# Square roots of the gate stage on GpSimd instead of ScalarE, and two additions with them

## The chip, the cores and the metric

One core of a Trainium2 chip. The metric is the device time of one execution in microseconds. The engines are TensorE (PE, its weight loads PEld), VectorE (DVE), ScalarE (ACT), GpSimd (POOL) and SyncE (SP, here the queue that issues most DMAs). Each runs its own list of instructions in order and waits for the others on semaphores.

## The reference, cut to what matters

The program computes two transformer layers on 4096 rows of 128 numbers. The change lies in the gate of the second layer's attention: for each row and head there are four branches (short FIR, long FIR, delta rule, direct value) of 32 numbers. Their statistics and the row go through a small network that gives four mixing weights, and the mix is normed by its mean square.

```python
def _stats(x):
    mean = jnp.mean(x, -1, keepdims=True)
    var = jnp.var(x, -1, keepdims=True)
    am = jnp.mean(jnp.abs(x), -1, keepdims=True)
    l2 = jnp.linalg.norm(x, axis=-1, keepdims=True)
    return jnp.concatenate([mean, var, am, l2], -1)
...
logits = jax.nn.gelu(gin @ gW1 + gb1, approximate=False) @ gW2 + gb2
logits = logits / jnp.exp(log_temp)[None, None]
probs = jax.nn.softmax(logits, -1)
...
o = probs[..., 0:1] * local_short + probs[..., 1:2] * local_long + probs[..., 2:3] * delta_out + probs[..., 3:4] * v_direct
o = o + jax.nn.sigmoid(conv_res_logit)[None, None, :, None] * local_short
o = o + alpha_id[None, None, :, None] * id_val
o = o * jax.lax.rsqrt(jnp.mean(o * o, -1, keepdims=True) + 1e-05) * o_norm_w
return o.reshape(b, l, NH * DV) @ Wo
```

After it come a residual sum with a layer norm and the choice of one expert of eight for each row, whose rows are scattered into the experts' regions.

## The kernel before

The program is a sequence of stages with a barrier of all engines between them. `gate_stage` is the last but one; the experts of the second layer follow it. It works on NG = 8 groups of 512 rows (GT = 4 tiles of 128). A group has 16 row-and-head columns per partition, so X, the four branches, is 128 x (4 x 16 x 32) = 128x2048, its per-branch statistics are 128x64 (`ssq`, the sums of squares), and the mean squares of the mix 128x16 (`ms`).

The stage is a software pipeline. In round n the statistics and the network of group n+1 run, the mixing and norm of group n, and the layer norm, choice and scatter of groups n-1 and n-2. The order on each engine is written by hand:

- VectorE, round n: subtract the maximum of the logits (`lg`, L2326); `statistics(n+1)` (L2259 `ssq`, L2260 sums, L2261 absolute sums, L2263 `msq`, L2265 variance); `sum_stats(n-1)`; softmax; `mix` (L2341, 128x2048), `half` (L2344, 128x1024), `osum` (L2345, 128x512), `o` (L2350); `best(n-1)`; `ms` (L2354); `choose(n-1)`; `on` (L2360), which waits for the deviation `rms`; `dispatch(n-1)`.
- ScalarE, round n: softmax Exp; `norms(n+1)` (L2134 Ln, L2138 Exp: the L2 norms of the branches, as exp(0.5 ln x)); `statistics(n+1)` (L2148, `sT`); `norm(n-1)` (L2173, `xo`), which waits for `shift` from GpSimd; `gelu(n+1)` (L2155) behind a table load; the square of `o` (L2204); `logits(n+1)` (L2161, `lgT`); a table load for Ln and Exp (L2207); `mixed_deviation(n)` (L2142 Ln, L2144 Exp: `rms`); `oc` (L2212); `square(n+2)` (L2127, `xc`, the squares of X).
- TensorE, round n: identity branch; `hidden_state(n+1)`; `hidden_statistics(n+1)`, which transposes the statistics once they and the norms are there; `logits(n+1)`; the transposes of `on`; `count(n-1)`; the projection.
- GpSimd, round n: `deviations(n-1)` (L2073, L2074, a power over 128x4 at L2067, `shift` at L2078 and L2079); `pick_sums(n-1)`; `scatter(n-2)` (a power over 128x4, two small ones, four indirect DMAs at L2096).
- SyncE loads X of group n+2 when `mix` of group n is done.

Powers on GpSimd are `tensor_tensor` with `ALU.pow` and a broadcast column of exponents (`powers`).

Of the kernel before, what the change touches and what calls it, by code (L numbers as in the profile page):

```python
# [22 lines left out]
P = 128  # L23
# [3 lines left out]
GT = 4  # L27
# [1778 lines left out]
def gate_stage(nc, sem, d_rows, l_rows, v_rows, s_rows, xT_rows, w, consts, route):  # L1806
# [13 lines left out]
    with ctx:  # L1820
# [24 lines left out]
        powers = sb("powers", [P, 2])  # L1845
        tiny = sb("tiny", [P, 2])
        lnq = sb("lnq", [P, NA, TH])
# [69 lines left out]
        s_lnq, s_lms, s_sq, s_s0, s_ssq, s_msq, s_l2, s_st = s("square_logarithms"), s("mixed_logarithms"), s("squared"), s("sums"), s("square_sums"), s("mean_squares"), s("norms"), s("stats")  # L1917
        s_stp, s_sT, s_h, s_hid = s("stats_transposed"), s("stats_copied"), s("hidden"), s("gelu")
        s_lt, s_lgT, s_lp, s_sh, s_ex = s("logits"), s("logits_scaled"), s("logits_by_row"), s("logits_shifted"), s("exps")
        s_id, s_mix, s_o, s_o2 = s("identity_branch"), s("mixed"), s("mixed_all"), s("mixed_squared")  # L1920
# [132 lines left out]
        @block.gpsimd  # L2053
        def _(pool):
            op = nc.gpsimd
            own = Steps(s_pool)

            def then(ins):

                pool.wait_ge(s_pool, own.mark(ins))  # L2060

            for a, value in ((stt[:], 0.0), (tiny[:, 0:1], 1e-30), (tiny[:, 1:2], 32.0 * LN_EPS), (powers[:, 0:1], -0.5), (powers[:, 1:2], -1.0), (c0[:, 0:2], 0.0),
                             (c1[:, 0:2], 0.0), (c2[:, 0:1], 0.0), (pad[:], 0.0), (base[0][:, 0:4], 0.0), (base[1][:, 0:4], 0.0)):
                op.memset(a, value).then_inc(s_set, 1)
            pool.wait_ge(s_set, 11)
            def power(out, base_of, k, width):
                return op.tensor_tensor(out, base_of, powers[:, k:k + 1].broadcast_to([P, width]), ALU.pow)  # L2067

            def deviations(n):
                b = n % 2  # L2070
                mean = mv[b][:, :, 0]
                pool.wait_ge(s_z, n + 1)
                then(op.tensor_scalar(vr[:], mv[b][:, :, 1], LN_EPS, None, ALU.add))  # L2073
                op.tensor_tensor(mg[b][:], mean.unsqueeze(2).broadcast_to([P, GT, NE]), gsum[:].unsqueeze(1).broadcast_to([P, GT, NE]),  # L2074
                                 ALU.mult).then_inc(s_rsv, 1)
                power(rsv[b][:], vr[:], 0, GT).then_inc(s_rsv, 1)
                pool.wait_ge(s_rsv, 2 * n + 2)
                then(op.tensor_tensor(shift[b][:], mean, rsv[b][:], ALU.mult))  # L2078
                op.tensor_scalar(shift[b][:], shift[b][:], -1.0, None, ALU.mult).then_inc(s_nb, 1)  # L2079

            def pick_sums(n):
                pool.wait_ge(s_pick, n + 1)
                then(op.tensor_tensor(c1[:, 2:], c0[:, 2:], c0[:, 1:1 + GT], ALU.add))
                op.tensor_tensor(c2[:, 1:], c1[:, 2:], c1[:, 0:GT], ALU.add).then_inc(s_pk, 1)

            def scatter(n):
                b = n % 2
                pool.wait_ge(s_se, n + 1)
                pool.wait_ge(s_xo, n + 1)
                power(xo[b][:, :, P + 1], se[:], 1, GT).then_inc(s_pr, 1)  # L2090
                op.tensor_copy(xo[b][:, :, P], tok[:]).then_inc(s_pr, 1)
                pool.wait_ge(s_pr, 2 * n + 2)
                then(op.tensor_scalar(tok[:], tok[:], float(GTOK), None, ALU.add))
                pool.wait_ge(s_slot, n + 1)
                for t in range(GT):
                    op.indirect_dma_start(route["regions"], bass.IndirectOffsetOnAxis(ap=seat[b][:, t:t + 1], axis=0),  # L2096
                                          xo[b][:, t, :], None).then_inc(s_scat[b], 16)

            pool.wait_ge(s_w, NW)
            then(op.tensor_copy(tok[:], C["token"][:, 0:GT]))  # L2100
            pool.wait_ge(s_wgc, 2)
            for n in range(NG):
                if n:
                    deviations(n - 1)
                    pick_sums(n - 1)
                if n >= 2:
                    scatter(n - 2)
            deviations(NG - 1)
            scatter(NG - 2)
            pick_sums(NG - 1)  # L2110
            scatter(NG - 1)
            for b in range(2):
                pool.wait_ge(s_scat[b], 64 * (NG // 2))

        @block.scalar
        def _(act):
# [11 lines left out]

            st4 = stt[:].rearrange("p j (a k) -> p a j k", k=4)[:, 0:NA]

            def norms(m):

                act.wait_ge(s_ssq, m + 1)
                op(lnq[:], ssq[:], ACT.Ln, bias=tiny[:, 0:1]).then_inc(s_lnq, 1)  # L2134
                act.wait_ge(s_lnq, m + 1)
                if m:
                    act.wait_ge(s_stp, m)
                op(st4[:, :, :, 3], lnq[:], ACT.Exp, scale=0.5).then_inc(s_l2, 1)  # L2138

# [49 lines left out]
            nc.scalar.preload_act_table_set("natural_log_exp_and_others")  # L2189
            square(1)  # L2190
            for n in range(NG):
                act.wait_ge(s_sh, n + 1)
# [20 lines left out]
                if n + 2 < NG:  # L2213
                    square(n + 2)
# [5 lines left out]
        def _(dve):  # L2220
# [8 lines left out]
            dve.wait_ge(s_set, 11)  # L2229
# [20 lines left out]
            def statistics(m):  # L2250
# [70 lines left out]
            for n in range(NG):  # L2321
# [195 lines left out]
```

## Time and profile before

| | us |
|---|---|
| median of 3 runs | 1421.6 |
| lowest and highest | 1410.85, 1422.29 |
| the profiled execution | 1421.6 |
| its span | 1419.8 |

| engine | busy us | share of the span |
|---|---|---|
| PE | 970.2 | 68% |
| PEld | 719.2 | 51% |
| DVE | 790.9 | 56% |
| ACT | 595.1 | 42% |
| POOL | 432.1 | 30% |

The profile is that of one execution. The span runs from the first to the last instruction; the device time lies 1.8 us above it. An engine's idle time costs only where something waits for that engine, so for one stage of many the timeline of that stage is what has to be read.

### The profile page before, as it was taken

The page shows a single profiled execution, that of the slowest core. Times are in us where ns is not written, and L with a number is a line of the kernel's source. Part 1 is how long each engine was busy: PE and PEld are TensorE (multiplying, and loading weights), DVE is VectorE, ACT ScalarE, POOL GpSimd, SP SyncE. Part 2 cuts the span into 40 slices and gives each one's busy share as a digit, 9 for nine tenths or more (in the row PEclk, how much of TensorE's full clock was granted, in tenths as well). Part 3 has the DMA queues.
Part 4 walks back from the last instruction along what each step waited for, and adds up shares of the span by engine and source line. Part 5 has one row for each costly group of instructions (what it writes and reads, how often), then busy time and mean ns, then how long its engine had stood idle before and what let it go on. Part 6 is the DMA issues. An engine that isn't in the chain of part 4 may idle for free. (4 is left out here: it accounts for less than half of the span.)

```text
span 1419.8 us, 34740 instructions
## 1 busy us (share of the span) xinstructions
PE 970.2 (68%) x12845; PEld 719.2 (51%) x12846; DVE 790.9 (56%) x2301; ACT 595.1 (42%) x1168; POOL 432.1 (30%) x525
## 2 busy tenths in 40 slices
PE   5776886797662999935565749488737566541996
PEld 2454554555551999922232337477714344330885
DVE  3655775767533555525878749421127657752665
ACT  1444444444530555525666642211133444331664
POOL 0111123311342444425434200100000243443676
PEclk7888987888755999965767769666556657765998
DMA  3112212221521222222232130511171211101110
GB/s 99 33 38 48 59 50 57 68 48 39 158 67 53 62 59 57 57 65 59 68 82 73 46 91 3 69 19 19 25 236 38 67 49 56 37 16 40 51 52 27
DMA packets 159862, 83.14 MB, mean 59 GB/s; under 512 B 63731, under 2 KB 149721, under 8 KB 159600
## 3 DMA queue, kind: packets, MB, share of 16 engines
q1 hardware_dynamic: 153072, 68.57, 19.1%
q0 software_dynamic: 6656, 12.70, 2.7%
q8 instruction: 94, 1.54, 0.5%
q14 instruction: 40, 0.33, 0.1%
HBM read 52.66 MB, written 29.61 MB: 58 GB/s over the span
## 5 line engine op out<-in xcount | busy, mean ns | idle before, releaser
L1065 ACT ACTIVATE bx_h<-bx_up,bx_cur 128x128 f32<-128x128 f32 x288 | 82.3, 369 | 101.9 <-PE bx_up L1036 101.9
L570 POOL TENSOR_TENSOR a_vx<-a_vx,a_con 128x2048 f32<-128x2048 f32 x8 | 36.2, 4523 | 283.4 <-DMA a_vx<-lion_values 283.4
L649 ACT ACTIVATE a_at<-a_scores 128x1024 f32<-128x1024 f32 x64 | 65.3, 1021 | 112.6 <-PE a_scores L500 112.5
L495 PE MATMUL a_scores<-a_rk,a_kx 32*128 32x128 f32 (+3 forms) x1024 | 64.3, 329 | 59.1 <-DVE a_at L841 56.2
L994 POOL DMA_INDIRECT chosen_b<-bx_ys,bx_to x72 | 74.6, 1036 | 90.8 <-DVE bx_ys L1108 89.4
L495 PEld LDWEIGHTS a_scores<-a_rk,a_kx 32*128 32x128 f32 x1024 | 48.3, 222 | 85.5 <-DVE a_at L841 70.0
L1036 PE MATMUL bx_up<-bx_xT,bx_cur 128*128 128x128 f32 x576 | 82.7, 288 | 2.1 <-DVE bx_cur L1081 1.0
L1018 PE MATMUL bx_down<-bk_w,bx_h 128*128 x576 | 81.9, 285 | 0.4 <-ACT bx_h L1065 0.4
L562 POOL DMA_INDIRECT regions_b<-a_xo,a_seat x64 | 63.7, 996 | 49.0 <-DVE a_seat L813 27.9
L1036 PEld LDWEIGHTS bx_up<-bx_xT,bx_cur 128*128 128x128 f32 x576 | 71.4, 195 | 10.6 <-DVE bx_cur L1081 3.5
L1018 PEld LDWEIGHTS bx_down<-bk_w,bx_h 128*128 128x128 f32 x576 | 69.9, 191 | 3.0 <-issue 0.6
L1282 PE MATMUL c_bank<-c_sq,c_con 128*128 128x512 f32 x32 | 30.2, 1098 | 55.1 <-DVE keep_attn L1446 45.9
L841 DVE COPY_PREDICATED a_at<-a_earlier,a_scores 128x256 f32<-128x256 uint32 x64 | 28.0, 438 | 67.6 <-ACT a_at L649 66.7
L1081 DVE TENSOR_SCALAR bx_cur<-bk_w 128x516 f32 x72 | 30.9, 429 | 57.2 <-issue 54.6
L500 PE MATMUL a_scores<-a_rk,a_kx 32*128 32x32 f32 (+3 forms) x1024 | 60.7, 310 | 2.0 <-issue 2.0
L1473 DVE SCALAR_TENSOR_TENSOR c_cv<-c_pad,c_taps,c_cv 128x512 f32<-128x512 f32 x72 | 60.9, 915 | 0.0
L2005 PE MATMUL g_small<-g_hid,g_gw 128*32 128x512 f32 x64 | 29.0, 1058 | 44.7 <-ACT g_hid L2155 44.7
L1274 PE MATMUL c_bank<-c_xT,c_wqkv 128*128 128x512 f32 x48 | 41.3, 1028 | 21.4 <-ACT c_xT L1375 21.4
L500 PEld LDWEIGHTS a_scores<-a_rk,a_kx 32*128 32x128 f32 x1024 | 49.7, 226 | 2.2 <-issue 2.2
L1744 POOL COPY r_kak<-keep_k 128x512 f32<-128x512 f32 x16 | 9.7, 616 | 128.0 <-POOLq L1518 76.5
L1036 PE MATMUL dx_up<-dx_xT,dx_cur 128*128 128x128 f32 x320 | 47.6, 294 | 1.2 <-ACT dx_cur L1054 0.3
L1054 ACT ACTIVATE dx_cur<-dk_w 128x516 f32 x40 | 25.3, 633 | 53.8 <-ACT dx_h L1065 26.6
(418 smaller groups left out, 2629.3 us busy)
## 6 DMA issues: line engine op xcount, KB each, us to landing
a_vx<-lion_values SPq DMA_DIRECT2D x32, 256.0 KB, 4.5
bx_xs<-regions_b SPq DMA_DIRECT2D x72, 65.0 KB, 1.8
bk_w<-in_b_w SPq DMA_DIRECT2D x16, 256.0 KB, 5.7
c_part<-chosen_b SPq DMA_DIRECT2D x16, 256.0 KB, 4.0
g_X<-rows SPq DMA_DIRECT2D x16, 256.0 KB, 3.7
dk_w<-in_d_w SPq DMA_DIRECT2D x16, 256.0 KB, 6.0
dx_xs<-regions_d SPq DMA_DIRECT2D x40, 65.0 KB, 1.8
a_xp<-in_a_xT SPq DMA_DIRECT2D x8, 256.0 KB, 5.3
```

The costliest lines, as they stand in the source:

```text
L495: mm(S4[:, g, o:o + P - 32 * q], kx[rows, 0, 4 * t + q].rearrange("p h j -> p (h j)"), rk[b][rows, 0, t * P + 32 * q:(t + 1) * P], start=T ...
L500: i = mm(S4[:, g, o + P - 32 * q:o + P + 32], kx[rows, 1, 4 * t + q].rearrange("p h j -> p (h j)"), rk[b][rows, 2, t * P:t * P + 32 * q + 32],
L562: nc.gpsimd.indirect_dma_start(route["regions"], bass.IndirectOffsetOnAxis(ap=seat[b][:, k, t:t + 1], axis=0), xo[b][k][:, t, :], None).th ...
L570: nc.gpsimd.tensor_tensor(vx[b][:], vx[b][:], C["vhead"].unsqueeze(1).broadcast_to([P, GTOK // 32, P]), ALU.mult).then_inc(s_vx, 1)
L649: op(at[m % 2][:], S4[:, :, 0:320].rearrange("p g (q k) -> p g q k", q=2)[:, :, :, 0:P], ACT.Copy).then_inc(s_ata, 1)
L994: nc.gpsimd.indirect_dma_start(dest, bass.IndirectOffsetOnAxis(ap=to[u][:, 0:1], axis=0), ys[u][:], None, bounds_check=dest.shape[0] - 1, ...
L1018: i = mm(BY[u % 2][:, 0:P], h[u % 2][:, f, :], w2[:, bass.ds(e, 1), f, :].rearrange("p e c -> p (e c)"), start=(f == 0), stop=(f == FC - 1))
L1036: i = mm(BU[u % 2][:, f * P:(f + 1) * P], cur[u % 2][:, f * P:(f + 1) * P], xT[u % 2][:], start=True, stop=True)
L1065: i = op(h[u % 2][:, f, :], BU[u % 2][:, f * P:(f + 1) * P], act_fn, bias=cur[u % 2][:, FC * P + f:FC * P + f + 1])
L1081: v.tensor_scalar(cur[u % 2][:], w1[:, bass.ds(e, 1), :].rearrange("p e c -> p (e c)"), 1.0, None, ALU.mult).then_inc(s_cur, 1)
L1274: mm(B[1 + k], wqkv[:, k, :], xT[:], start=True, stop=True).then_inc(s_p, 1)
L1473: ins = v.scalar_tensor_tensor(seqs(cv[k][j % 2][:]), pad[k][:, :, j:SEQ + j], taps[:, k, j:j + 1], seqs(cv[k][1 - j % 2][:]), ALU.mult, A ...
```

## The change

The Ln and Exp pairs on ScalarE that made the L2 norms and the deviation of the mix go, with their two semaphores, their tiles and the hand-placed loads of the table that holds both functions. GpSimd computes both as powers: `norms(m)` with exponent 0.5 over 128x64, `mixed_deviation(n)` with exponent -0.5 over 128x16 after an addition of epsilon. GpSimd also takes `half` and `osum` from VectorE (`mixed(n)`), with one semaphore each. Its order in round n becomes norms(n+1), deviations(n-1), mixed(n), mixed_deviation(n), pick_sums(n-1), scatter(n-2). On VectorE the sums over X move ahead of `ssq`, `best(n-1)` fills the place between `mix` and `o`, and `choose(n-1)` follows `o`. On ScalarE `square(n+1)` stands at the head of round n instead of `square(n+2)` at its end, which is the same place in the list but for the opening.

```diff
+            st4 = stt[:].rearrange("p j (a k) -> p a j k", k=4)[:, 0:NA]
...
+            def norms(m):
+                pool.wait_ge(s_ssq, m + 1)
+                if m:
+                    pool.wait_ge(s_stp, m)
+                op.tensor_tensor(st4[:, :, :, 3], ssq[:], powers[:, 0:1].unsqueeze(1).broadcast_to([P, NA, TH]), ALU.pow
+                                 ).then_inc(s_l2, 1)
...
+            def mixed(n):
+                pool.wait_ge(s_mix, n + 1)
+                op.tensor_tensor(half[:], mix[:, 0:2], mix[:, 2:4], ALU.add).then_inc(s_half, 1)
+                pool.wait_ge(s_half, n + 1)
+                if n:
+                    pool.wait_ge(s_o, n)
+                op.tensor_tensor(osum[:], half[:, 0], half[:, 1], ALU.add).then_inc(s_os, 1)
+
+            def mixed_deviation(n):
+                pool.wait_ge(s_ms, n + 1)
+                then(op.tensor_scalar(msp[:], ms[:], 32.0 * LN_EPS, None, ALU.add))
+                power(rms[:], msp[:], 1, TH).then_inc(s_rms, 1)
...
             pool.wait_ge(s_wgc, 2)
+            norms(0)
             for n in range(NG):
+                if n + 1 < NG:
+                    norms(n + 1)
                 if n:
                     deviations(n - 1)
+                mixed(n)
+                mixed_deviation(n)
+                if n:
                     pick_sums(n - 1)
                 if n >= 2:
                     scatter(n - 2)
...
-            def norms(m):
-
-                act.wait_ge(s_ssq, m + 1)
-                op(lnq[:], ssq[:], ACT.Ln, bias=tiny[:, 0:1]).then_inc(s_lnq, 1)
-                act.wait_ge(s_lnq, m + 1)
-                if m:
-                    act.wait_ge(s_stp, m)
-                op(st4[:, :, :, 3], lnq[:], ACT.Exp, scale=0.5).then_inc(s_l2, 1)
-
-            def mixed_deviation(n):
-                act.wait_ge(s_ms, n + 1)
-                op(msp[:], ms[:], ACT.Ln, bias=tiny[:, 1:2]).then_inc(s_lms, 1)
-                act.wait_ge(s_lms, n + 1)
-                op(rms[:], msp[:], ACT.Exp, scale=-0.5).then_inc(s_rms, 1)
...
-            act.wait_ge(s_set, 11)
-            nc.scalar.preload_act_table_set("natural_log_exp_and_others")
-            norms(0)
             statistics(0)
             gelu(0)
             act.wait_ge(s_pv, 1)
             logits(0)
-            nc.scalar.preload_act_table_set("natural_log_exp_and_others")
-            square(1)
             for n in range(NG):
+                if n + 1 < NG:
+                    square(n + 1)
                 act.wait_ge(s_sh, n + 1)
                 op(pr[:], lg[:], ACT.Exp).then_inc(s_ex, 1)
                 if n >= 2:
                     top_exps(n - 2)
                 if n + 1 < NG:
-                    norms(n + 1)
                     statistics(n + 1)
...
                 if n + 1 < NG:
                     logits(n + 1)
-                    nc.scalar.preload_act_table_set("natural_log_exp_and_others")
-                mixed_deviation(n)
                 act.wait_ge(s_ot, n + 1)
                 if n:
                     act.wait_ge(s_pj, n)
                 op(oc[:], I, ACT.Copy).then_inc(s_oc, 1)
-                if n + 2 < NG:
-                    square(n + 2)
...
+                v.tensor_reduce(st4[:, :, :, 0], X[b][:], AX_X, ALU.add).then_inc(s_s0, 1)
                 dve.wait_ge(s_sq, m + 1)
                 if m:
-                    dve.wait_ge(s_lnq, m)
+                    dve.wait_ge(s_l2, m)
                 v.tensor_reduce(ssq[:], xc[:], AX_X, ALU.add).then_inc(s_ssq, 1)
-                v.tensor_reduce(st4[:, :, :, 0], X[b][:], AX_X, ALU.add).then_inc(s_s0, 1)
...
+                if n:
+                    dve.wait_ge(s_half, n)
                 v.tensor_tensor(mix[:], X[n % 2][:], pr[:].rearrange("p j a -> p a j").unsqueeze(3).broadcast_to([P, NA, TH, 32]),
                                 ALU.mult).then_inc(s_mix, 1)
-                dve.wait_ge(s_mix, n + 1)
-                then(v.tensor_tensor(half[:], mix[:, 0:2], mix[:, 2:4], ALU.add))
-                then(v.tensor_tensor(osum[:], half[:, 0], half[:, 1], ALU.add))
+                if n:
+                    best(n - 1)
+                dve.wait_ge(s_os, n + 1)
                 dve.wait_ge(s_id, n + 1)
...
                 v.tensor_tensor(o[:], osum[:], I.rearrange("p (j c) -> p j c", c=32), ALU.add).then_inc(s_o, 1)
                 if n:
-                    best(n - 1)
+                    choose(n - 1)
                 dve.wait_ge(s_o2, n + 1)
                 v.tensor_reduce(ms[:], o2[:], AX_X, ALU.add).then_inc(s_ms, 1)
-                if n:
-                    choose(n - 1)
```

## Rows read from the trace of the kernel before

**Rows 1.** Windows view, gate stage: busy us of PE, PEld, DVE, ACT, POOL; clock

```profile
1031.00:1302.00 271.00, 145.03 (x549) 90.79 (x549) 156.78 (x436) 101.81 (x176) 82.31 (x124) 0.66 0.22 68
```

**Rows 2.** Timeline of DVE, one round: start, length (us), operation, [idle before]

```profile
1140.55 0.69 DVE L2360 TENSOR_TENSOR g_on<-g_o,g_rms 128x512 f32<-128x512 f32 x1 [3.04 <-ACT g_rms L2144]
...
1145.05 2.29 DVE L2259 TENSOR_REDUCE g_ssq<-g_xc 128x64 f32<-128x2048 f32 x1 [0.55 <-ACT g_xc L2127]
...
1151.94 0.27 DVE L2265 TENSOR_TENSOR g_stt<-g_ssq,g_msq 128x64 f32<-128x64 f32 x1
...
1164.25 0.69 DVE L2354 TENSOR_REDUCE g_ms<-g_o 128x16 f32<-128x512 f32 x1 [2.90 <-ACT g_o L2204]
...
1168.39 0.69 DVE L2360 TENSOR_TENSOR g_on<-g_o,g_rms 128x512 f32<-128x512 f32 x1 [3.04 <-ACT g_rms L2144]
```

**Rows 3.** Timeline of ACT, the same round

```profile
1153.35 0.60 ACT L2148 ACTIVATE g_sT<-g_small 128x512 f32<-128x512 f32 x1 [5.29 <-PE g_small L1995]
...
1158.39 1.51 ACT L2173 ACTIVATE g_xo<-g_sum,g_shift,g_rsv 128x128 f32<-128x128 f32 x4 [4.44 <-POOL g_shift L2079]
...
1159.91 1.28 ACT L2155 ACT_TABLE_LOAD   x1
...
1161.21 2.42 ACT L2155 ACTIVATE g_hid<-g_hidden,g_gb 128x512 f32<-128x512 f32 x4
...
1163.51 0.65 ACT L2204 ACTIVATE g_o<-g_o 128x512 f32<-128x512 f32 x1
...
1165.64 0.78 ACT L2161 ACTIVATE g_lgT<-g_small,g_itc 128x512 f32<-128x512 f32 x1 [1.49 <-PE g_small L2005]
...
1168.07 0.22 ACT L2144 ACTIVATE g_rms<-g_msp 128x16 f32<-128x16 f32 x1
```

**Rows 4.** View of the tile `on`: ns min/median/max, first and last start

```profile
L2360 DVE TENSOR_TENSOR g_on<-g_o,g_rms x8: 691/692/693, 1085.0 to 1269.3; 128x512 f32<-128x512 f32 x8
```

**Rows 5.** Timeline of the opening and of the last full round

```profile
1053.06 0.17 ACT L2181 ACTIVATE g_gsum<-g_small 128x8 f32<-128x8 f32 x1
...
1054.92 0.31 ACT L2138 ACTIVATE g_stt<-g_lnq 128x64 f32<-128x64 f32 x1
...
1065.66 0.22 DVE L2326 TENSOR_TENSOR g_lg<-g_small,g_mx 128x64 f32<-128x64 f32 x1
...
1251.52 0.69 DVE L2360 TENSOR_TENSOR g_on<-g_o,g_rms 128x512 f32<-128x512 f32 x1 [2.88 <-ACT g_rms L2144]
```

**Rows 6.** POOL groups by shape: count | busy us, mean ns | idle

```profile
L570 POOL TENSOR_TENSOR a_vx<-a_vx,a_con 128x2048 f32<-128x2048 f32 x8 | 36.2, 4523 | 283.4 <-DMA a_vx<-lion_values 283.4
...
L2096 POOL DMA_INDIRECT regions_d<-g_xo,g_seat x32 | 31.9, 997 | 11.2 <-issue 7.3 <-POOL g_tok L2093 3.9
...
L990 POOL TENSOR_TENSOR dx_rsv<-dx_vr,dx_power 128x1 f32<-128x1 f32 x40 | 22.8, 569 | 3.3
...
L1323 POOL TENSOR_TENSOR c_part<-c_part 128x512 f32<-128x512 f32 x8 | 12.1, 1509 | 0.6
...
L2067 POOL TENSOR_TENSOR g_rsv<-g_vr,g_powers 128x4 f32<-128x4 f32 x8 | 8.4, 1047 | 0.0
```

**Rows 7.** Timeline in an earlier stage, and that line's own view (min/median/max ns)

```profile
655.53 1.34 POOL L1321 TENSOR_TENSOR c_part<-c_part 128x512 f32<-128x512 f32 x1
...
655.68 1.75 DVE L1473 SCALAR_TENSOR_TENSOR c_cv<-c_pad,c_taps,c_cv 128x512 f32<-128x512 f32 x1
...
L1473 DVE SCALAR_TENSOR_TENSOR c_cv<-c_pad,c_taps,c_cv x72: 737/744/1750, 651.6 to 820.5; 128x512 f32<-128x512 f32 x72
```

**Rows 8.** Timeline of all engines where a power and `mix` overlap

```profile
1154.07 1.04 POOL L2067 TENSOR_TENSOR g_rsv<-g_vr,g_powers 128x4 f32<-128x4 f32 x1
...
1154.71 2.29 DVE L2341 TENSOR_TENSOR g_mix<-g_X,g_pr 128x2048 f32<-128x2048 f32 x1
...
1155.19 1.87 POOL L2078 TENSOR_TENSOR g_shift<-g_mv,g_rsv 128x4 f32<-128x4 f32 x1
```

**Rows 9.** Timeline of POOL after the last round

```profile
1279.56 0.24 POOL L2079 TENSOR_SCALAR g_shift<-g_shift 128x4 f32<-128x4 f32 x1
```

More of the change, by code:

```diff
@@ L1844, in gate_stage @@
         gsum = sb("gsum", [P, NE])
-        powers = sb("powers", [P, 2])
-        tiny = sb("tiny", [P, 2])
-        lnq = sb("lnq", [P, NA, TH])
+        powers = sb("powers", [P, 3])
         xT = [sb(f"xT{i}", [P, GTOK]) for i in range(3)]
@@ L1916, in gate_stage @@
         s_pa, s_pv, s_wg, s_wgc = s("parameters_scalar"), s("parameters_vector"), s("gate_products"), s("gate_products_copied")
-        s_lnq, s_lms, s_sq, s_s0, s_ssq, s_msq, s_l2, s_st = s("square_logarithms"), s("mixed_logarithms"), s("squared"), s("sums"), s("square_sums"), s("mean_squares"), s("norms"), s("stats")
+        s_sq, s_s0, s_ssq, s_msq, s_l2, s_st = s("squared"), s("sums"), s("square_sums"), s("mean_squares"), s("norms"), s("stats")
         s_stp, s_sT, s_h, s_hid = s("stats_transposed"), s("stats_copied"), s("hidden"), s("gelu")
         s_lt, s_lgT, s_lp, s_sh, s_ex = s("logits"), s("logits_scaled"), s("logits_by_row"), s("logits_shifted"), s("exps")
-        s_id, s_mix, s_o, s_o2 = s("identity_branch"), s("mixed"), s("mixed_all"), s("mixed_squared")
+        s_id, s_mix, s_half, s_os, s_o, s_o2 = s("identity_branch"), s("mixed"), s("mixed_pairs"), s("mixed_sum"), s("mixed_all"), s("mixed_squared")
         s_ms, s_rms, s_on, s_ot, s_oc, s_pj = s("mixed_mean_square"), s("mixed_deviation"), s("normed"), s("normed_transposed"), s("normed_copied"), s("projected")
@@ L2060, in then @@
                 pool.wait_ge(s_pool, own.mark(ins))
-            for a, value in ((stt[:], 0.0), (tiny[:, 0:1], 1e-30), (tiny[:, 1:2], 32.0 * LN_EPS), (powers[:, 0:1], -0.5), (powers[:, 1:2], -1.0), (c0[:, 0:2], 0.0),
+            for a, value in ((stt[:], 0.0), (powers[:, 0:1], 0.5), (powers[:, 1:2], -0.5), (powers[:, 2:3], -1.0), (c0[:, 0:2], 0.0),
                              (c1[:, 0:2], 0.0), (c2[:, 0:1], 0.0), (pad[:], 0.0), (base[0][:, 0:4], 0.0), (base[1][:, 0:4], 0.0)):
                 op.memset(a, value).then_inc(s_set, 1)
-            pool.wait_ge(s_set, 11)
+            pool.wait_ge(s_set, 10)
+            st4 = stt[:].rearrange("p j (a k) -> p a j k", k=4)[:, 0:NA]
             def power(out, base_of, k, width):
                 return op.tensor_tensor(out, base_of, powers[:, k:k + 1].broadcast_to([P, width]), ALU.pow)
+            def norms(m):
[4 more added lines that the diff above has]
+                                 ).then_inc(s_l2, 1)
             def deviations(n):
@@ L2075, in deviations @@
                                  ALU.mult).then_inc(s_rsv, 1)
-                power(rsv[b][:], vr[:], 0, GT).then_inc(s_rsv, 1)
+                power(rsv[b][:], vr[:], 1, GT).then_inc(s_rsv, 1)
                 pool.wait_ge(s_rsv, 2 * n + 2)
@@ L2089, in scatter @@
                 pool.wait_ge(s_xo, n + 1)
-                power(xo[b][:, :, P + 1], se[:], 1, GT).then_inc(s_pr, 1)
+                power(xo[b][:, :, P + 1], se[:], 2, GT).then_inc(s_pr, 1)
                 op.tensor_copy(xo[b][:, :, P], tok[:]).then_inc(s_pr, 1)
@@ L2127, in square @@
                 op(xc[:], X[m % 2][:], ACT.Square).then_inc(s_sq, 1)
-            st4 = stt[:].rearrange("p j (a k) -> p a j k", k=4)[:, 0:NA]
-            def norms(m):
-                act.wait_ge(s_ssq, m + 1)
-                op(lnq[:], ssq[:], ACT.Ln, bias=tiny[:, 0:1]).then_inc(s_lnq, 1)
-                act.wait_ge(s_lnq, m + 1)
-                if m:
-                    act.wait_ge(s_stp, m)
-                op(st4[:, :, :, 3], lnq[:], ACT.Exp, scale=0.5).then_inc(s_l2, 1)
-            def mixed_deviation(n):
-                act.wait_ge(s_ms, n + 1)
-                op(msp[:], ms[:], ACT.Ln, bias=tiny[:, 1:2]).then_inc(s_lms, 1)
-                act.wait_ge(s_lms, n + 1)
-                op(rms[:], msp[:], ACT.Exp, scale=-0.5).then_inc(s_rms, 1)
             def statistics(m):
@@ L2228, in _ @@
             dve.wait_ge(s_w, NW)
-            dve.wait_ge(s_set, 11)
+            dve.wait_ge(s_set, 10)
             dve.wait_ge(s_pa, 3)
```

## The prediction, made before the changed kernel was run

> **What bounds the kernel now.** I read the profile in this order: the windows view, to see how much of the time the changed stage holds; the timelines of VectorE and ScalarE over one round of that stage; the POOL groups by shape, for prices; then single moments where two engines want the same thing. The stage holds 271 of 1419.8 us and no engine is full in it: PE is busy 145 us, VectorE 157, ScalarE 102, POOL 82 [rows 1]. So it runs at the length of a loop of waits, and the loop has to be read, not the busy shares. Rounds are spaced by `on` (L2360): 1140.55 to 1168.39, so 27.84 us [rows 2]. Within a round, counted from the start of `on`: `lg` ends at 3.95 (`ssq` starts 0.55 of idle time later), `ssq` ends at 6.8, the variance column is done at 11.7, `sT` starts at 12.8, then ScalarE stands still until 17.8 for `shift` from POOL, does the norm (1.51), a table load (1.28), four GELUs (2.42) and the square of `o`, done at 23.6 [rows 2, 3]. `ms` (0.69) is ready at 24.4, but Ln and Exp run only after `lgT` (25.1 to 25.9) and a second table load, so `rms` is ready at 27.7 and `on` follows [rows 2, 3]. The first `on` is at 1085.0 and the last at 1269.3 [rows 4]: six rounds of 27.75 from there to 1251.52, and a last one of 17.8 without statistics of a next group [rows 4, 5].
>
> **The prices.** The change puts two powers on POOL that the kernel does not have: one over 128x64 (norms), one over 128x16 (mixed deviation). The only powers in the trace are 128x4 at 1047 ns and 128x1 at 569 ns [rows 6]. Three columns more cost 478 ns, 159 ns each. Bounds: if everything beyond the fourth column were free, both cost 1.04 us; if each column costs what the second to fourth cost, 0.57 + 63 x 0.159 = 10.6 us and 0.57 + 15 x 0.159 = 2.95 us. I take the upper ends: the two rows already show a cost that grows by the column, and nothing in them hints that it stops. The two additions that move to POOL: `half` (1024 columns) lies between 512 columns at 1.51 us and 2048 at 4.52 us [rows 6]; I take 2.5, and 1.4 for `osum` (512). On VectorE the last of them ended some 1.9 us after `mix` and hid nothing.
>
> **The shared way into memory.** POOL and VectorE hold each other up. A POOL addition of 1.34 us began at 655.53, and a VectorE instruction with two operands in SBUF, started at 655.68, took 1.75 us; the same line has a median of 0.74 elsewhere, so it got going about 0.2 us before POOL was done [rows 7]. The other way round, `shift` (128x4) took 1.87 us beside `mix` [rows 8] and its successor 0.24 us where VectorE was quiet [rows 9]. Against this, `mix` started 0.64 us into a 128x4 power and was not held: 2.29 us, its usual length [rows 8]. A power of four columns seems to have fetched its operands by then; one of 64 has sixteen times as many to fetch over ten microseconds. I take it that it holds VectorE's two-operand instructions until near its end, and keep "never holds" as the other bound.
>
> The Trainium skill (SBUF — State Buffer, Who interferes with whom) states that a VectorE instruction with two SBUF inputs and a GpSimd instruction that reads SBUF exclude each other, and that the first to start keeps the shared pair for its whole instruction. The pair at 655 us agrees but for the 0.2 us; the four-column power at 1154.07 does not [rows 7, 8]. By the page the new power would hold VectorE for all of its length, by the four-column row for none of it: 1485 against 1461 us below.
>
> **The change, part by part**, counted from `on` in a steady round. (a) The sum over X moves ahead of `ssq`. It hides the wait for the square (0.55 [rows 2]), but `ssq` now ends after two reductions, at 3.95 + 4.5 = 8.45. (b) The power starts at 8.5 on POOL if POOL is free: the scatter of the group before lies ahead of it, a 128x4 power, two small ones and four indirect DMAs at about 1.0 us plus gaps [rows 6], some 7 us from `on` + 0.6, so it is just done. The power ends at 19.1; Exp delivered the same column before the variance was done, at no cost. (c) Queued behind the power on POOL are deviations(n-1) and the mixing; queued behind VectorE's held `msq` are the variance, the sum statistics of the group before, the softmax and `mix`. `msq` goes at 19.1, the variance is done at 19.7. (d) As before, `sT` follows 1.1 later, at 20.8; the POOL power of deviations 1.9 later, 21.55 to 22.6; `mix` 2.5 later, 22.2 to 24.5 [rows 2, 3, 8]. `shift` waits for `mix` again, its successor is done at 24.9. (e) ScalarE then runs what it ran before: norm, table load, GELUs: 24.9 + 1.5 + 1.3 + 2.4 = 30.1. POOL's `half` and `osum` end at 24.9 + 2.5 + 1.4 = 28.8 and VectorE's `o` at 29.6, under cover of the GELUs; without that cover they would cost 2 us more than VectorE's did. (f) Square 30.75, `ms` 31.5, the small addition 0.3, the power 2.95: `rms` at 34.9. This part removes the wait for `lgT` and the table load before Ln, but gives the gain back: from the square's end to `rms` it took 4.1 us before and takes 4.15 now. The load itself does not vanish, it moves ahead of the softmax Exp, where VectorE's reductions hide it. Round: 34.95 instead of 27.84, +7.1.
>
> The other rounds. Opening: norms(0) waits for the copies at 1053.23 and the power ends at 1063.85, where Exp ended at 1055.23: +8.6, and +0.5 for the held variance [rows 5]. From `lg` (1065.88) to the first `on` it was 19.1; now 4.5 + 10.6 + 0.6 to the variance, 1.1 + 0.6 for `sT`, 1.25 to the table load, 1.3 + 2.4, but the mixing is later still (`mix` ends at 19.3, `o` at 24.0), so `on` at 28.75: +9.6. The second round gains 1.6 because there `ssq` had waited longer for its square, so it is +5.5. Five rounds at 7.1 are 35.5. The last, 17.8 before, has no large power: `mix` ends at 12.0, `shift` 12.4, `o` 17.1, square 17.75, `rms` 21.9, so +4.1. What follows it (scatter, sum statistics) is ordered as before: 0. Sum: 9.1 + 9.6 + 5.5 + 35.5 + 4.1 = 63.8 us. The profiled execution took 1421.6 us (span 1419.8), which is also the median of the three runs, so the forecast is 1421.6 + 63.8, **1485 us**.
>
> **The rivals.**
> *Never held.* Then `sT` starts at 20, `shift` is done at 21.2, the GELUs end at 26.5, `on` comes at 31.35: +3.5 a round. With 8.6 + 7.1 + 1.9 + 5 x 3.5 + 4.1 = 39 it is 1461 us. For it: the 128x4 power beside `mix`. Against it: the pair at 655.
> *A cheap power, and faster.* If 64 columns cost little more than four (1.04 us), the column of norms is ready before the variance, `shift` no longer waits behind VectorE's `half`, and `rms` loses the wait for `lgT`, the table load and two activations: `on` at 24.5, -3.3 a round, in all -0.9 - 0.7 - 5.0 - 5 x 3.3 + 2.2 = -21, so 1401 us. The deciding point: the sum holds 8 powers of each width, 8 x (63 + 15) = 624 columns beyond the first of each; it is zero where a column costs 0.159 - 63.8/624 = 0.057 us, so 4.1 us for 64 columns. Against it: it needs the price per column to fall to a third of what two rows show.
> *Half price.* At about 0.07 us a column (5 us and 1.6 us) the change adds some 8 us: 1430, not told from no change.
> *Dearer.* If `half` and `osum` meet VectorE's small two-operand instructions of best(n-1), or the scatter is not done when `ssq` ends, 1 to 3 us a round more: 1495 to 1505.
>
> **How the numbers follow.** Forecast (linear price, held) 0.50; never held 0.26; faster 0.08; half price 0.08; dearer 0.08. The low bound goes down to the unheld case with a price 10% under the line, 39 - 8 x 1.2 = 29, so 1450; the high bound allows the forecast 10% more, 64 + 10, and some of the dearer case: 1500. About 1% (14 us) is what this kernel can tell from no change; its three runs lie between 1410.85 and 1422.29. Faster 0.07, same 0.09, slower 0.84.
>
> **What would show it.** Right: POOL powers of some 10.6 us (128x64, eight) and 2.95 us (128x16, eight); `msq` or the wait before it stretched until the power ends; ScalarE idle before `sT` some 15 us a round; rounds of about 35 us, the last about 22. The table loads stay at two a round. Wrong: a 128x64 power under 5 us; a short `msq` with the power running, which means the unheld case; a change of time outside the stage.

## The result, and the profile after

The changed kernel takes 1455.26 us (median, 1450.02 to 1463.79) against 1417.92 us (1410.85 to 1422.29) for the kernel before in the same comparison. The ratio is 1.027, 95% interval 1.020 to 1.034: slower, by some 37 us. The forecast was 1485 us with a range of 1450 to 1500, so the sign and the range held, but the added time was forecast at 64 us and came out at 37. The case that came true is the rival "never held" (1461 us), to which 0.26 had been given; the number lies in the range only because the low end had been put at that case.

The prices first. These are the POOL groups by shape of the changed kernel; they answer to the powers of [rows 6] (count | busy us, mean ns | idle before).

```profile
L2073 POOL TENSOR_TENSOR g_stt<-g_ssq,g_powers 128x64 f32<-128x64 f32 x8 | 84.9, 10608 | 44.4 <-DVE g_ssq L2261 33.1 <-ACT g_gsum L2190 11.3
...
L2067 POOL TENSOR_TENSOR g_rms<-g_msp,g_powers 128x16 f32<-128x16 f32 x8 | 23.4, 2924 | 0.7
L2090 POOL TENSOR_TENSOR g_half<-g_mix 128x1024 f32<-128x1024 f32 x8 | 18.7, 2343 | 0.0
L2094 POOL TENSOR_TENSOR g_osum<-g_half 128x512 f32<-128x512 f32 x8 | 10.1, 1265 | 0.6
```

The 128x64 power takes 10.61 us and the 128x16 power 2.92 us, where the line through two rows had given 10.6 and 2.95. Now one full round of the changed kernel, VectorE first, then POOL and ScalarE (timelines: start us, us, operation, [idle before <-releaser]). It answers to [rows 2, 3, 8].

```profile
1157.72 0.69 DVE L2361 TENSOR_TENSOR g_on<-g_o,g_rms 128x512 f32<-128x512 f32 x1 [3.47 <-POOL g_rms L2067]
...
1163.68 2.27 DVE L2261 TENSOR_REDUCE g_ssq<-g_xc 128x64 f32<-128x2048 f32 x1
...
1168.07 0.27 DVE L2264 SCALAR_TENSOR_TENSOR g_msq<-g_stt 128x64 f32<-128x64 f32 x1
1168.37 0.27 DVE L2266 TENSOR_TENSOR g_stt<-g_ssq,g_msq 128x64 f32<-128x64 f32 x1
...
1171.14 2.29 DVE L2344 TENSOR_TENSOR g_mix<-g_X,g_pr 128x2048 f32<-128x2048 f32 x1
...
1189.10 0.69 DVE L2361 TENSOR_TENSOR g_on<-g_o,g_rms 128x512 f32<-128x512 f32 x1 [3.47 <-POOL g_rms L2067]
```

```profile
1166.04 10.62 POOL L2073 TENSOR_TENSOR g_stt<-g_ssq,g_powers 128x64 f32<-128x64 f32 x1 [0.62 <-DVE g_ssq L2261]
...
1178.67 0.24 POOL L2086 TENSOR_SCALAR g_shift<-g_shift 128x4 f32<-128x4 f32 x1
1178.89 2.33 POOL L2090 TENSOR_TENSOR g_half<-g_mix 128x1024 f32<-128x1024 f32 x1
1181.30 1.26 POOL L2094 TENSOR_TENSOR g_osum<-g_half 128x512 f32<-128x512 f32 x1
```

```profile
1177.88 0.60 ACT L2157 ACTIVATE g_sT<-g_small 128x512 f32<-128x512 f32 x1 [14.28 <-PE g_small L1993]
1178.95 1.50 ACT L2182 ACTIVATE g_xo<-g_sum,g_shift,g_rsv 128x128 f32<-128x128 f32 x4 [0.47 <-POOL g_shift L2086]
1180.68 1.28 ACT L2164 ACT_TABLE_LOAD   x1 [0.23 <-PE g_hidden L1998]
1181.98 2.42 ACT L2164 ACTIVATE g_hid<-g_hidden,g_gb 128x512 f32<-128x512 f32 x4
1184.27 0.64 ACT L2209 ACTIVATE g_o<-g_o 128x512 f32<-128x512 f32 x1
```

The round is 31.38 us. It is the shortest of the five full ones, whose mean is 31.5. `msq`, the variance and `mix` all run inside the power at 0.27, 0.27 and 2.29 us, the lengths they have elsewhere: nothing holds them. ScalarE stands still for 14.3 us before `sT`, because the power ends at 1176.66 and the transposes wait for its column. ScalarE's waits over five full rounds, before and after, say the same in total (engine, line <- awaited: us in total, times, longest). Before, from 1112.7 to 1251.5:

```profile
ACT g_sT L2148 <- PE g_small L1995: 25.0, 5, 5.3
ACT g_xo L2173 <- POOL g_shift L2079: 23.7, 5, 4.8
ACT g_lnq L2134 <- DVE g_ssq L2259: 11.3, 5, 2.3
ACT g_oc L2212 <- PE g_identity L2040: 9.8, 5, 2.0
```

After, from 1126 to 1284:

```profile
ACT g_sT L2157 <- PE g_small L1993: 71.9, 5, 14.5
ACT g_oc L2215 <- PE g_identity L2038: 19.1, 5, 4.0
...
ACT g_xo L2182 <- POOL g_shift L2086: 2.3, 5, 0.5
```

The wait for the statistics grows by 47 us and that for the transposes of `on` by 9; the wait for `ssq` (11.3) goes, and of that for `shift` (23.7) only 2.3 is left. That is 23.5 us more in all, less some 1 us a round for the activations that ScalarE no longer runs, near the 18.9 us by which the five rounds grew. ScalarE had already stood idle for 12 us a round in the first three of these waits, which is why 10.6 us of power cost less than 4 us a round.

Where the profiled time went, each stretch from `on` to `on` or from the stage's first ScalarE instruction (1043.02 before, 1036.08 after) to the first table load of the next stage (1309.18, 1345.37):

| stretch | before | after | difference | forecast case | never held |
|---|---|---|---|---|---|
| opening, to the first `on` | 42.0 | 60.5 | +18.5 | +18.7 | +15.7 |
| second round | 27.7 | 29.7 | +2.0 | +5.5 | +1.9 |
| five full rounds | 138.8 | 157.7 | +18.9 | +35.5 | +17.5 |
| last round | 17.8 | 21.6 | +3.9 | +4.1 | +4.1 |
| from the last `on` to the next stage | 39.9 | 39.7 | -0.2 | 0 | 0 |
| the stage | 266.2 | 309.3 | +43.1 | +63.8 | +39.2 |

The two profiled executions differ by 35.2 us, since the unchanged stages took 8 us less in the one after (6.9 of them ahead of this stage). Such differences come with the same code: over the experiments below, which change nothing ahead of this stage, it starts between 1027.15 (e6) and 1047.67 (e3).

### The profile page after: what moved, and what is told of

The parts are those of the page before. It is cut to its first block and busy times, and to the rows that moved or that the text cites. A ratio compares the mean times of both kernels' runs of the same rounds, so it can differ in the third digit from the quotient of the medians.

```text
span 1455.0 us, 34737 instructions
## 1 busy us (share of the span) xinstructions
PE 971.9 (67%) x12845; PEld 719.9 (49%) x12846; DVE 777.2 (53%) x2285; ACT 584.6 (40%) x1135; POOL 559.8 (38%) x564
## 3 DMA queue, kind: packets, MB, share of 16 engines
q1 hardware_dynamic: 153072, 68.57, 18.5%
## 5 line engine op out<-in xcount | busy, mean ns | idle before, releaser
L2073 POOL TENSOR_TENSOR g_stt<-g_ssq,g_powers 128x64 f32<-128x64 f32 x8 | 84.9, 10608 | 44.4 <-DVE g_ssq L2261 33.1
L562 POOL DMA_INDIRECT regions_b<-a_xo,a_seat x64 | 63.6, 994 | 48.8 <-DVE a_seat L813 27.7
L1993 PE MATMUL g_small<-g_con,g_stt 128*128 128x128 f32 x32 | 8.7, 426 | 68.2 <-issue 57.1
L2157 ACT ACTIVATE g_sT<-g_small 128x512 f32<-128x512 f32 x8 | 4.8, 597 | 111.0 <-PE g_small L1993 111.0
```

Source lines behind the costliest of these rows:

```text
L562: nc.gpsimd.indirect_dma_start(route["regions"], bass.IndirectOffsetOnAxis(ap=seat[b][:, k, t:t + 1], axis=0), xo[b][k][:, t, :], None).th ...
L2073: op.tensor_tensor(st4[:, :, :, 3], ssq[:], powers[:, 0:1].unsqueeze(1).broadcast_to([P, NA, TH]), ALU.pow).then_inc(s_l2, 1)
```

## The experiments

Each kernel is told by its edit against the changed kernel or the kernel before. The length of a round is the mean of the six from the first `on` to the seventh, the last round stands beside it, and the stage is measured in the profiled execution as above. Each group of experiments had its own runs of the kernel before: medians of 1420.9 us for e2, e3 and e7, 1416.8 for e5, e6 and e8, 1414.8 for e10. The ratios refer to these and are taken over all runs, not from the medians (e3 has 1.025 by its medians).

| kernel | median us | ratio to before (95%) | round us | last round us | stage us |
|---|---|---|---|---|---|
| before | 1417.9 | 1 | 27.75 | 17.8 | 266.2 |
| changed | 1455.3 | 1.027 (1.020 to 1.034) | 31.24 | 21.6 | 309.3 |
| e3 only the norms on GpSimd | 1455.9 | 1.020 (1.014 to 1.026) | 30.08 | 17.8 | 297.3 |
| e5 only the deviation | 1417.1 | 1.001 (0.998 to 1.003) | 27.88 | 20.0 | 269.3 |
| e6 only the additions | 1408.2 | 0.996 (0.992 to 1.000) | 26.83 | 19.0 | 264.4 |
| e2 changed, norms on ScalarE | 1410.8 | 0.992 (0.988 to 0.997) | 25.93 | 21.7 | 261.8 |
| e7 changed, half the columns | 1424.9 | 1.003 (1.000 to 1.005) | 27.55 | 21.7 | 276.5 |
| e8 `best` ahead of `mix` | 1406.8 | 0.992 (0.989 to 0.996) | 25.43 | 21.9 | 257.7 |
| e10 `shift` ahead of `mix` | 1398.7 | 0.988 (0.983 to 0.993) | 24.06 | 20.7 | 245.8 |

e1, e9 and e11 ran once each (1461.3, 1498.6 and 1477.2 us); they are there for their traces, not for their times.

### Which part costs: the norms back on ScalarE (e2), and alone on GpSimd (e3)

My theory now was that the latency of the 128x64 power is the loss and that the rest of the change gains. The rival: the additions, the deviation, or GpSimd's longer list.

```diff
 # e2, against the changed kernel
-            norms(0)
             for n in range(NG):
-                if n + 1 < NG:
-                    norms(n + 1)
...
+                act.wait_ge(s_ssq, m + 1)
+                op(lnq[:], ssq[:], ACT.Ln, bias=tiny[:, 0:1]).then_inc(s_lnq, 1)
+                act.wait_ge(s_lnq, m + 1)
+                if m:
+                    act.wait_ge(s_stp, m)
+                op(st4[:, :, :, 3], lnq[:], ACT.Exp, scale=0.5).then_inc(s_l2, 1)
```

> The changed kernel with only the norms back on ScalarE as Ln and Exp (and the table of both loaded behind the logits, off the path to rms). Theory A (the 10.6 us of the 128x64 power are the loss): rounds of about 26.4 us against 27.8 before and 31.4 changed, the last about 21.6, the time some 7 us under the kernel before, 1411. Theory B (the loss lies in the additions and the deviation of the mix that moved, or in GpSimd's longer list): rounds stay above 29 us and the time above 1435.

Measured: 1410.8 us, 0.992 of before; full rounds of 25.7 to 26.4 us (26.2 on average), the last 21.7. That is the first theory in both numbers. e3 is the other side of it, the kernel before with `norms(m)` as the only thing moved:

> The kernel before with the norms alone moved to a GpSimd power. Theory A (latency of that power): sT starts 0.8 us behind the power, 5.5 us later than before; ScalarE had idled 4.4 us there anyway, so a round grows by only about 1.9 us to 29.7; opening +8.6, first round +5.9, in all about +26 us, 1444. Theory B (the norms are not the cause): no more than 3 us over the kernel before.

Measured: 1.020, rounds of 30.1 us against 29.7 expected, last round unchanged at 17.8. The stage grew by 31.1 us against 26 expected; 17.1 of them lie in the opening, which waits for two such powers, those of the first two groups. So one edit of the three makes the kernel slower by 2% (1.4 to 2.6), and with that edit taken out the whole is 0.8% under the kernel before. The parts don't simply sum, since they share the round: the norms alone cost 2.3 us a round, and taken out of the changed kernel they give 5.3 back.

### The price by the column (e7)

e7 leaves the norms of two of the four branches out, so its output is not that of the reference; it shows only what half the width costs.

```diff
-                op.tensor_tensor(st4[:, :, :, 3], ssq[:], powers[:, 0:1].unsqueeze(1).broadcast_to([P, NA, TH]), ALU.pow
+                op.tensor_tensor(st4[:, 0:2, :, 3], ssq[:, 0:2], powers[:, 0:1].unsqueeze(1).broadcast_to([P, 2, TH]), ALU.pow
```

> The changed kernel with the norms of two of the four branches left out: the power covers 128x32 instead of 128x64 columns. The line through the prices gives 0.57 + 31 x 0.159 = 5.5 us for it. If the loss follows the width of the power, a round falls from 31.4 to about 26.8 us (the chain then goes over shift, which waits for mix, and no longer over the power), and the time from 1455 to about 1418, the same as the kernel before. If the power is not what the round waits for, rounds stay near 31 us.

Measured: the 128x32 power takes 5.47 us, on the line (5.5). The time falls to 1424.9, not told from before by 1%, as expected from the shorter power. But full rounds are 27.6 to 28.0 us, not 26.8. The timeline of e7 shows where the missing microsecond goes, and the view of the tile `vr` (ns min/median/max) that it is so in most rounds:

```profile
1149.03 5.48 POOL L2073 TENSOR_TENSOR g_stt<-g_ssq,g_powers 128x32 f32<-128x32 f32 x1 [0.69 <-DVE g_ssq L2261]
...
1154.13 2.29 DVE L2344 TENSOR_TENSOR g_mix<-g_X,g_pr 128x2048 f32<-128x2048 f32 x1
1154.60 1.91 POOL L2080 TENSOR_SCALAR g_vr<-g_mv 128x4 f32<-128x4 f32 x1
...
1158.48 1.50 ACT L2182 ACTIVATE g_xo<-g_sum,g_shift,g_rsv 128x128 f32<-128x128 f32 x4 [2.58 <-POOL g_shift L2086]
```

```profile
L2080 POOL TENSOR_SCALAR g_vr<-g_mv x8: 215/1908/2008, 1099.2 to 1282.7; 128x4 f32<-128x4 f32 x8
```

The power ends just after `mix` has begun, and now the first small instruction behind it (`vr`, 0.23 us elsewhere) is held for 1.91 us until `mix` ends; the whole chain to `shift` comes after that. Before, only `shift` itself met `mix` [rows 8]. Part of the cost of a queued power is thus which VectorE instruction its successors fall upon; how much of the round it is, was not separated.

### The other two parts alone (e5, e6)

```diff
 # e5, against the kernel before: the deviation of the mix on GpSimd
+                then(op.tensor_scalar(msp[:], ms[:], 32.0 * LN_EPS, None, ALU.add))
+                power(rms[:], msp[:], 0, TH).then_inc(s_rms, 1)
 # e6, against the kernel before: half and osum on GpSimd, best(n-1) in their place
+                op.tensor_tensor(half[:], mix[:, 0:2], mix[:, 2:4], ALU.add).then_inc(s_half, 1)
...
+                op.tensor_tensor(osum[:], half[:, 0], half[:, 1], ALU.add).then_inc(s_os, 1)
```

> The kernel before with the deviation of the mix alone moved to a GpSimd power (128x16, 2.9 us). From the square of o to on it took 4.1 us over ScalarE and takes 4.15 over GpSimd, so full rounds stay at 27.8 us; in the last round ScalarE had been ready 0.6 us behind ms and GpSimd needs 3.3, so it grows from 17.8 to 20.5: +3 us in all, 0.2%, not told from no change. Rival: GpSimd's later pick_sums and scatter push the counts and cost 1 us a round, +10 us.

Measured: 1.001 (0.998 to 1.003), rounds 27.9, the last 20.0 against 17.8. The exchange is even, as step (f) of the prediction had it: a 2.9 us power for a table load and the wait for `lgT`.

> The kernel before with half and osum alone moved to GpSimd, best(n-1) in their place. shift's second instruction no longer waits for VectorE's half, so ScalarE starts its norm 1.2 us earlier and the GELUs with it, and the additions (3.6 us) run under the GELUs: full rounds at 26.6 us, -1.2; the last round, without GELUs, +2.3. In all some -5 us. Rival: the additions are slower on GpSimd (3.6 against 1.9 us) and that shows: rounds +1.7, +14 us in all.

Measured: 0.996 (0.992 to 1.000), not told from no change, rounds 26.8 against 26.6 expected, the last 19.0 against 20.1. Slower instructions on GpSimd (3.6 us for 1.9) made the round shorter: the second instruction of `shift` takes 0.28 us (median) where it took 1.2 beside VectorE's `half`, and the additions run under the GELUs.

The two parts alone do not add up to e2: 27.75 + 0.13 - 0.92 gives a round of 26.96 us, and e2 has 25.93. e2 also has the sums over X ahead of `ssq`, which neither e5 nor e6 has and which was not run alone, so that last microsecond is either this order or the parts helping each other.

### Does a power hold VectorE? (e1, e9, e11)

This was the step that failed, so it was measured by itself. e1 moves the two-operand instructions of VectorE to the very start of the power:

```diff
-                v.tensor_reduce(st4[:, :, :, 2], X[b][:], AX_X, ALU.add, apply_absolute_value=True)
                 dve.wait_ge(s_s0, m + 1)
...
-                v.tensor_tensor(st4[:, :, :, 1], ssq[:], msq[:], ALU.subtract).then_inc(s_st, 1)
+                v.tensor_tensor(st4[:, :, :, 1], ssq[:], msq[:], ALU.subtract)
+                v.tensor_reduce(st4[:, :, :, 2], X[b][:], AX_X, ALU.add, apply_absolute_value=True).then_inc(s_st, 1)
```

> The changed kernel with one swap on VectorE: the two-operand instructions msq and variance (128x64, 0.27 us each) stand directly behind ssq and the absolute sums after them, so that they meet the first tenths of a microsecond of the 128x64 power instead of its third microsecond. Theory A (a power fetches its operands early, then leaves the shared way free): one of the two is stretched by some tenths of a microsecond, or the power starts as much later, rounds stay at 31.4 to 31.6 us. Theory B (a power never excludes VectorE at all): both stay at 0.25 to 0.29 us and the power starts at its usual distance behind ssq. Theory C (it holds all along, and the forecast was right in this step): the second takes about 10 us and rounds grow to about 35 us.

In the timeline of e1 the second of them starts 0.14 us into the power:

```profile
1169.97 0.27 DVE L2263 SCALAR_TENSOR_TENSOR g_msq<-g_stt 128x64 f32<-128x64 f32 x1
1170.14 10.62 POOL L2073 TENSOR_TENSOR g_stt<-g_ssq,g_powers 128x64 f32<-128x64 f32 x1 [0.72 <-DVE g_ssq L2261]
1170.28 0.28 DVE L2265 TENSOR_TENSOR g_stt<-g_ssq,g_msq 128x64 f32<-128x64 f32 x1
```

Its median over eight is 0.286 us where it was 0.27: at most hundredths, and the mean round stays at 31.3 us. Theory C is out; A and B are not told apart by 64 columns. e9 puts a power of 256 columns into the opening, beside 24 VectorE additions whose result is thrown away:

```diff
+            pool.wait_ge(s_ssq, 1)
+            then(op.tensor_tensor(wide_out[:], ssq[:].rearrange("p a j -> p (a j)").unsqueeze(1).broadcast_to([P, 4, 64]),
+                                  powers[:, 0:1].unsqueeze(1).broadcast_to([P, 4, 64]), ALU.pow))
             norms(0)
...
+            for i in range(24):
+                own.restart(dve)
+                then(v.tensor_tensor(half[:], X[0][:, 0:2], X[0][:, 2:4], ALU.add))
```

> The changed kernel with one power of 128x256 columns more on GpSimd in the opening, and 24 VectorE additions of 128x1024 (two operands in SBUF, 1.22 us each) beside it; both results are thrown away. The line gives 0.41 + 256 x 0.159, some 41 us, for the power. Theory A (a power excludes VectorE only while it fetches operands, and 64 columns fit in what it fetches at once): one or more additions are stretched, by up to the fetching time of the columns beyond what fits, in the extreme by some 30 us. Theory B (a power never excludes VectorE for a time that shows): all 24 stay at 1.22 us.

The timeline of e9 at the power, and the view of the additions' tile (ns min/median/max, first and last start):

```profile
1047.84 1.22 DVE L2329 TENSOR_TENSOR g_half<-g_X 128x1024 f32<-128x1024 f32 x1 [0.23 <-ACT g_gsum L2194]
1047.85 42.25 POOL L2124 TENSOR_TENSOR g_wide_out<-g_ssq,g_powers 128x256 f32<-128x256 f32 x1 [11.30 <-ACT g_gsum L2194]
1049.20 1.42 DVE L2329 TENSOR_TENSOR g_half<-g_X 128x1024 f32<-128x1024 f32 x1
```

```profile
L2329 DVE TENSOR_TENSOR g_half<-g_X x24: 1224/1225/1415, 1047.8 to 1079.4; 128x1024 f32<-128x1024 f32 x24
```

One addition of 24 is stretched, by 0.19 us (the second one, 1415 for 1225 ns); the median of all is 1225. The first had begun at 1047.84, a hair ahead of the power, and seems to have kept it waiting until it ended at 1049.06: 42.25 less that 1.2 is 41.0 us, which is the line 0.41 + 256 x 0.159 once more. So theory A, as far as one stretched addition can show it: there is a short exclusion at the start of the power and none in the 41 us behind it. That the power fetches its operands in that moment is a reading, not something that the trace shows. e11 has an addition of 128x1024 in the power's place:

```diff
-                                  powers[:, 0:1].unsqueeze(1).broadcast_to([P, 4, 64]), ALU.pow))
+                                  powers[:, 0:1].unsqueeze(1).broadcast_to([P, 16, 64]), ALU.add))
```

> The run with the wide power once more, with one GpSimd addition of 128x1024 (some 2.3 us) in the place of the power of 128x256. If GpSimd holds VectorE as long as it fetches operands, and an addition fetches for nearly its whole length, one of the 24 VectorE additions behind it is stretched by about 2 us, where it was 0.19 us beside a power of 41 us. If the kind of operation makes no difference, the stretch stays at some 0.2 us.

The timeline and the same view of e11:

```profile
1054.17 2.97 POOL L2124 TENSOR_TENSOR g_wide_out<-g_ssq,g_powers 128x1024 f32<-128x1024 f32 x1 [11.13 <-ACT g_gsum L2194]
1055.53 2.69 DVE L2329 TENSOR_TENSOR g_half<-g_X 128x1024 f32<-128x1024 f32 x1
```

```profile
L2329 DVE TENSOR_TENSOR g_half<-g_X x24: 1224/1225/2695, 1054.2 to 1087.0; 128x1024 f32<-128x1024 f32 x24
```

One is stretched by 1.47 us; I had expected 2. It ends at 1058.22 and needs 1.22, so it got going at 1057.0, some 0.15 us before the POOL addition ended at 1057.14, as in [rows 7]. The POOL instruction's own work is about 1.8 us by estimate (2.97 less the 1.2 that the first addition held it; `half`, as wide but with other operands, takes 2.34). A GpSimd addition thus excludes VectorE for most of its length, and a power over ten times as long for 0.19 us. The pair at 655 us [rows 7] was an addition, and I had carried its behaviour over to a power.

### A version that beats both (e8, e10)

Norms on ScalarE, additions on VectorE, the deviation on GpSimd, the sums over X ahead of `ssq`; and something done about `mix` standing in the way of `shift`. e8 has `best(n-1)` ahead of `mix`, and `choose(n-1)` ahead of `ms`:

```diff
 # e8, against e5
+                v.tensor_reduce(st4[:, :, :, 0], X[b][:], AX_X, ALU.add).then_inc(s_s0, 1)
                 dve.wait_ge(s_sq, m + 1)
...
+                if n:
+                    best(n - 1)
                 v.tensor_tensor(mix[:], X[n % 2][:], pr
```

> A version meant to beat both: norms on ScalarE as before, half and osum on VectorE as before, the deviation of the mix on GpSimd, the sums over X ahead of ssq, and best(n-1) ahead of mix, so that shift is done before mix can hold GpSimd up. If the norm of ScalarE waits for shift and nothing else, shift is done 1.5 us earlier than with mix first, and the GELUs and the square of o follow: rounds of about 25.4 us against 26.4 with the additions on GpSimd and 27.8 before, in all some -13 us, 1408. Rival: mix, 1.8 us later, takes the place of shift, then o ends after the GELUs and rounds stay at 26.4 or more.

Measured: 0.992 (0.989 to 0.996), full rounds of 25.7 us on average, 0.3 over the expectation. `shift` is free of `mix` (0.20 us, in the view of its tile below, where the kernel before had a median of 1.88), and the rival is partly right: ScalarE now waits 1.0 us for `o` behind the GELUs.

```profile
L2078 POOL TENSOR_TENSOR g_shift<-g_mv,g_rsv x8: 201/202/211, 1091.6 to 1263.9; 128x4 f32<-128x4 f32 x8
```

```profile
1170.44 2.29 DVE L2343 TENSOR_TENSOR g_mix<-g_X,g_pr 128x2048 f32<-128x2048 f32 x1
...
1175.47 0.63 ACT L2205 ACTIVATE g_o<-g_o 128x512 f32<-128x512 f32 x1 [1.01 <-DVE g_o L2352]
```

e10 lets `mix` go as soon as `shift` is done and moves the search behind `ms`, into the wait for `rms`:

```diff
 # e10, against e8
                 if n:
                     best(n - 1)
+                    dve.wait_ge(s_nb, n)
                 v.tensor_tensor(mix[:], X[n % 2][:], pr
...
                 v.tensor_reduce(ms[:], o2[:], AX_X, ALU.add).then_inc(s_ms, 1)
+                if n:
+                    best_index(n - 1)
+                    choose(n - 1)
```

> The version with best(n-1) ahead of mix, cut in two: only its three small instructions stand ahead of mix, which then waits for shift; the search for the best and the choice go behind ms, where VectorE waits for rms anyway. ScalarE had waited 1.0 us for o behind the GELUs; with mix 1.2 us earlier that wait goes: rounds of 24.8 us against 25.75, in all some -6 us more, 1401. Rival: picks come later and GpSimd's pick_sums with them, the counts wait and take back as much; rounds stay at 25.7.

Measured: 1398.7 us, 0.988 (0.983 to 0.993), rounds of 24.06 on average and 24.0 to 24.7 when full, a little under the 24.8 expected. It is the fastest of all, 1.2% under the kernel before. `shift` keeps its 0.20 us, and `mix` starts 0.73 us after it, with only the three small instructions of `best` between the softmax and `mix`; ScalarE's wait for `o` is gone. So what e10 gains over e8 (1.4 us a round) comes from `mix` starting earlier, not from a shorter `shift`:

```profile
1191.99 0.20 POOL L2078 TENSOR_TENSOR g_shift<-g_mv,g_rsv 128x4 f32<-128x4 f32 x1
...
1192.72 2.29 DVE L2346 TENSOR_TENSOR g_mix<-g_X,g_pr 128x2048 f32<-128x2048 f32 x1
```

## Why the prediction was right and where it was wrong

- **The prices** were right: 10.61 and 2.92 us against 10.6 and 2.95, and 5.47 (32 columns) and 41.0 (256) lie on the same line. The two additions took 3.6 us where 3.9 was taken.
- **"I take it that it holds VectorE's two-operand instructions until near its end"** was the step that failed. `msq`, variance and `mix` ran inside the power unheld, e1 and e9 show that a power excludes VectorE for at most 0.2 us, and e11 that an addition does it for most of its length. The row that spoke against the step, `mix` 0.64 us into a 128x4 power [rows 8], was the one to weigh: same operation, other width. The pair of [rows 7] was of another operation. The error was worth 3.6 us in each of five full rounds and in the second one, and 3.0 in the opening: 24.6 us of the 63.8.
- The Trainium skill (SBUF — State Buffer, Who interferes with whom) calls the shared pair an exclusive lock and says of VectorE's 2-port modes that whoever issues first gets it for the whole instruction; the prediction carried that over to a power. e11 is near such a lock (excluded until 0.15 us before the end), e9 is not: 0.19 us of 41. Here the measurement decides.
- **The round in the unheld case** was worked out at 31.35 us and measured at 31.38 in the round above, 31.5 in the mean of five; its parts, (b) and (e), hold: the power ends at `on` + 18.9 (19.1), the GELUs at 26.7 (26.5). Its sum gave +39 us, from 1421.6 to 1461. The medians differ by 37.3 and the stage itself grew by 43.1, on either side of it. That the total comes so near is in part luck, since the unchanged stages of the two profiled executions differ by 8 us.
- **(f), the even exchange for `rms`**, was right and e5 shows it alone: 27.88 us a round against 27.75, +2.3 in the last where +4.1 was for both moves together (+3.9 measured).
- **The opening** came to +18.5, where the unheld case had +15.7; that this is the forecast case's +18.7 is luck, as nothing was held there either. 1.2 us were gone before the power (10.63 us at 1047.65) began: TensorE's first products of the hidden state took 6.26 us where the kernel before had 5.05, and e5 and e6, with the same code there, have 4.85 and 6.24. Behind it TensorE's share grew, below.
- **The table loads** stayed at two a round and lay where step (f) put them, ahead of the softmax Exp.
- **The rival "cheap power, and faster"** fell on the price, but its mechanism is real: with the power over 64 columns gone (e2) the rest of the change is worth -0.8%, where the sum had said -21 us (1.5%) for a power of 1.04 us in each place; e2 keeps the 2.9 us one.

## What to carry to other kernels

Before work moves to an engine that does it slowly, ask what waits for its result, not how busy the engine is: GpSimd was 30% busy and had the room, yet one 10.6 us instruction on the loop cost 2% of the whole program, while 3.6 us of additions that ran under other work shortened the round by 0.9 us. A price that grows by the column can be taken from two narrow rows, and here it held over a factor of 64. Contention must be taken from a row with the same operation. And where two engines exclude each other, the order of a small instruction on one and a long one on the other is worth a look: from e5 to e8 the round fell by 2.4 us with no instruction faster by itself, though two other moves on VectorE came along.

## What the runs showed of the hardware that was not expected

A GpSimd power shuts out VectorE's two-operand instructions only for a moment: 0.19 us of 41 for 256 columns. The other way round it does not matter how little GpSimd wants: `vr` over 128x4 took 1.91 us beside `mix` in e7.

TensorE ran at the lower of its two levels behind the long wait. The windows view of TensorE (stretch, us, busy us and count, granted clock, DMA share, GB/s), the changed kernel while it waits for the power and behind it, and then the products of the statistics:

```profile
1166.00:1176.00 10.00, 3.42 (x8) 0.81 0.22 67
1176.00:1181.00 5.00, 3.17 (x12) 0.50 0.49 140
```

```profile
1178.53 2.09 PE L1998 MATMUL g_hidden<-g_sT,g_g1s 32*128 32x512 f32 x8 [0.69 <-ACT g_sT L2157]
```

and the kernel before at the same place:

```profile
1149.00:1153.00 4.00, 4.00 (x13) 0.94 0.17 54
1153.00:1155.20 2.20, 1.45 (x11) 1.00 0.00 0
```

```profile
1154.00 1.14 PE L2000 MATMUL g_hidden<-g_sT,g_g1s 32*128 32x512 f32 x8 [0.69 <-ACT g_sT L2148]
```

At 0.50 (1.2 GHz) the four products of the statistics (eight matmul instructions in the trace) take 2.09 us together, at 1.00 (2.4 GHz) 1.14; TensorE had stood still for 7.3 us before the transposes. In full rounds ScalarE's norm covers all but 0.2 us of that; in the first round nothing does, and the table load there starts 2.2 us behind `sT` where it was 1.25 before. That is about 1 us of the opening's excess of 2.8, beside the 1.2 us ahead of the power; the rest was not taken apart.
